# A row scan taken in pairs of rows: convolutions, inverse DFTs and transposes regrouped on TensorE, relu and next_u in opposite group order

**Profiler page.** How to read it: one execution, slowest core, us unless ns; L and a number is a source line. 1 busy time by engine, 2 the same in 40 slices (tenths; PEclk the granted TensorE clock), 3 DMA queues, 4 the chain that set the end, 5 groups by cost and what they waited for, 6 DMA issues and landing times.

```text
span 3984.3 us, 89342 instructions
## 1 busy us (share of the span) xinstructions
PE 3679.7 (92%) x29964; PEld 1878.2 (47%) x29964; DVE 2546.7 (64%) x4789; ACT 1930.8 (48%) x3588; POOL 56.4 (1%) x96
## 2 busy tenths in 40 slices
PE   5888888845759999999999999999999999999998
PEld 1333333335635555555555555555555555555554
DVE  3555555515337777777777777777777777777775
ACT  4555555534524444444444444444444444444444
POOL 1000000000000000000000000000000000000000
PEclk9999999957879999999999999999999999999999
DMA  9999999947877767676767777777777676767774
GB/s 351 345 348 354 346 358 345 322 55 140 184 196 204 204 199 207 199 208 199 208 199 208 199 207 199 204 200 203 202 201 206 198 208 199 208 200 207 200 207 127
DMA packets 1308178, 891.95 MB, mean 224 GB/s; under 512 B 109872, under 2 KB 1223984, under 8 KB 1307824
## 3 DMA queue, kind: packets, MB, share of 16 engines
q1 hardware_dynamic: 1304960, 887.02, 74.8%
q0 software_dynamic: 3120, 3.76, 0.3%
HBM read 584.43 MB, written 306.18 MB: 224 GB/s over the span
## 4 chain that ended last, share of the span: by engine, by line
PE 79%; DMA 11%; SPq 6%; DVE 2%; issue 1%; ACT 0%; ACTq 0%; DVEq 0%
PE ps L562 33%; PE ps L575 13%; PE ps L525 13%; PE ps L538 11%; DMA arena<-in_x_dram 10%; PE ps L408 7%; SPq L252 2%; SPq L287 1%; SPq L303 1%; SPq L321 1%; PE ps L497 1%; SPq L264 1%; PE ps L480 1%; DMA row_spectra<-arena 1%; DVE arena L756 1%
## 5 line engine op out<-in xcount | busy, mean ns | idle before, releaser
L562 PE MATMUL ps<-arena,conv_w 64*64 64x512 f32 x12288 | 1417.2, 588 | 1.6 <-issue 1.0
L676 ACT ACTIVATE arena<-ps,bias 128x512 f32<-128x512 f32 x1024 | 688.0, 687 | 1439.1 <-DVE arena L908 1436.8
L908 DVE SCALAR_TENSOR_TENSOR arena<-ps,neg_bias,arena 128x512 f32<-128x512 f32 x1022 | 720.2, 746 | 639.1 <-PE ps L562 639.1
L562 PEld LDWEIGHTS ps<-arena,conv_w 64*64 64x64 f32 x12288 | 481.4, 132 | 839.5 <-issue 834.6
L685 ACT ACTIVATE arena<-ps,norm 128x512 f32<-128x512 f32 x1024 | 737.0, 774 | 54.3 <-PE ps L538 54.2
L922 DVE TENSOR_TENSOR arena<-ps,arena 128x512 f32<-128x512 f32 x1024 | 654.3, 680 | 3.3 <-PE ps L575 3.3
L575 PEld LDWEIGHTS ps<-tables,arena 128*128 128x128 f32 x4096 | 438.5, 141 | 416.7 <-issue 416.0
L408 PE MATMUL ps<-arena,tables 128*64 128x512 f32 x2048 | 507.4, 648 | 128.3 <-DMA arena<-in_x_dram 128.3
L525 PE MATMUL ps<-arena,tables 64*64 64x512 f32 x4096 | 562.4, 619 | 39.5 <-DVE arena L900 36.8
L630 ACT ACTIVATE arena<-arena 128x512 f32<-128x512 f32 x640 | 409.3, 644 | 353.7 <-DMA arena<-in_x_dram 344.3
L575 PE MATMUL ps<-tables,arena 128*128 128x128 f32 x4096 | 559.5, 280 | 0.4 <-DVE arena L922 0.4
(11 more groups left out here) (69 smaller groups left out, 897.9 us busy)
## 6 DMA issues: line engine op xcount, KB each, us to landing
arena<-in_x_dram SPq DMA_DIRECT2D x256, 1024.0 KB, 9.6
arena<-in_x_dram SPq DMA_DIRECT2D x1024, 256.0 KB, 4.5
out_dram<-arena SPq DMA_DIRECT2D x1024, 256.0 KB, 3.5
row_spectra<-arena SPq DMA_DIRECT2D x16, 2048.0 KB, 22.1
arena<-row_spectra SPq DMA_DIRECT2D x128, 256.0 KB, 3.5
arena<-in_L_conv_W_dram SPq DMA_DIRECT2D x32, 128.0 KB, 4.3
arena<-modes_out SPq DMA_DIRECT2D x32, 128.0 KB, 4.2
modes_out<-arena SPq DMA_DIRECT2D x8, 256.0 KB, 6.2
```

Of the source, the lines that this page charges most:

```text
L562: last = nc.tensor.matmul(ps[4 + g][to:to + 64, :], conv[rows, m, :], moving(g, m)[rows], start=(m == 0), stop=(m == 2))
L676: nc.scalar.activation(r[g][t_slot % 2], ps[4 + g][:, :], ACT.Relu, bias=bias[:, 0:1]).then_inc(r_done, 1)
L908: nc.vector.scalar_tensor_tensor(u[g][:, :, :, 1:P + 1], ps[4 + g][:, :].rearrange("p (a q j) -> p a q j", a=2, q=2), neg_bias[:, 0:1], gx ...
```

**Old kernel.**

| | before |
|---|---|
| median of 3 runs | 3990.07 us |
| the profiled execution: own time, span | 3985.97 us, 3984.3 us |
| granted TensorE clock over the span; in 2000 to 3000 us | 0.959; 1.00 |
| busy in 2000 to 3000 us: PE, DVE, ACT | 1000.0, 720.1, 487.9 us |
| DMA engines busy in 2000 to 3000 us | 71% |
| one instruction in the scan: convolve (L562), transposes (L575, L538), column_idft (L525) | 588, 280, 273, 615 ns |
| next_u (L908), relu (L676), normalise (L685), add_r (L922) | 746, 687, 774, 680 ns |
| add_y: group 0 (L897); group 1 in two halves (L899, L900) | 692; 414 each ns |

**Reference program.**

```python
x = x + _L0_conv_ref(_gn(x), L0_conv_W)     # _gn: group norm, 16 groups of 2 channels
x = x + _L1_conv_ref(_gn(x), L1_conv_w, L1_conv_b)

# L0: xf = rfft2(x); low = xf[:, :32, :32, :]; irfft2(pad(einsum('bxyc,xycd->bxyd', low, W)))
# L1: rows = transpose(x, (1, 0, 2, 3))
def step(carry, row):
    x = row + carry
    r = relu(conv_row(x) + b)               # 5 taps along the width, 32 -> 32 channels
    return (r, r)
```

**Modification.** TensorE takes two rows in one step: convolve(t), column_idft(t+8), column_idft(t+9), convolve(t+1), transpose_r(t), transpose_x1(t+6), transpose_r(t+1), transpose_x1(t+7). The PSUM banks outside the convolution are shared: 0/1 hold the even inverse DFTs and the odd transpose_r, 2/3 the odd inverse DFTs and the even transpose_x1, 6/7 the even transpose_r and the odd transpose_x1, and each wait is set by what last used the banks. relu takes group 1 first and then group 0, which also waits for next_u of group 0; next_u takes group 0 first and then group 1, which also waits for relu of group 1. convolve waits for both relus of the row before at its start. VectorE's order is next_u(t), add_y(t+8), add_y(t+9), next_u(t+1), add_r(t), add_r(t+1). transpose_r(t) comes in the step of row t rather than in the one behind.

```diff
...
             def column_idft(n, c, slot, q):
                 if q == 0:
                     pe.wait_ge(vc_in[slot % 4], 16 * (slot // 4 + 1) + 4 * (c - slot))
-                wait(pe, x1_done, 2 * n)
+                first = 0 if q % 2 == 0 else 2
+                if isinstance(n, int) and n <= 8:
+                    if q % 2 == 0 or n == 3:
+                        wait(pe, x1_done, 2 * n - 2)
+                    else:
+                        wait(pe, gx_done, 2 * (n - 5) + 2)
+                elif q % 2 == 0:
+                    pe.wait_ge(out_done, 2 * (n - 8))
+                else:
+                    pe.wait_ge(gx_done, 2 * (n - 5) + 2)
                 pe.sem_inc(idft_begun, 1)
                 for half in range(2):
                     for g in range(G):
                         rows = slice(64 * g, 64 * g + 64)
...
-            def transpose_x1(n, slot, pair, k):
-                wait(pe, gx_done, 2 * (n - 1) + k + 1)
-                g, a = divmod(pair, 2)
-                if k == 1 and g == 1:
-                    a = 1 - a
-                for h in range(k, CH, 2):
-                    for qh in range(2):
-                        at = P * (2 * (h // 2) + qh)
-                        last = nc.tensor.transpose(ps[2 + k][:, at:at + P],
-                                                   x1[slot][:, g, h, qh, 2 * a:2 * a + 2, :].rearrange("p b n -> p (b n)"),
-                                                   ident)
-                last.then_inc(t_done, 1)
+            def transpose_x1(n, slot, pair):
+                if pair % 2 == 0:
+                    first = 2
+                    if isinstance(n, int) and n + 3 >= H:
+                        pe.wait_ge(x1_done, 2 * H)
+                        pe.wait_ge(gx_done, 2 * (n - 2) + 2)
+                    else:
+                        pe.wait_ge(x1_done, 2 * n + 8)
+                else:
+                    first = 6
+                    if isinstance(n, int) and n < 7:
+                        wait(pe, gx_done, 2 * (n - 2) + 2)
+                    else:
+                        pe.wait_ge(out_done, 2 * (n - 7) + 2)
+                g, a0 = divmod(pair, 2)
+                for k in range(2):
+                    a = 1 - a0 if k == 1 and g == 1 else a0
+                    for h in range(k, CH, 2):
+                        for qh in range(2):
+                            at = P * (2 * (h // 2) + qh)
+                            last = nc.tensor.transpose(ps[first + k][:, at:at + P],
+                                                       x1[slot][:, g, h, qh, 2 * a:2 * a + 2, :]
+                                                       .rearrange("p b n -> p (b n)"), ident)
+                    last.then_inc(t_done, 1)
             def moving(g, m):
                 if m == 1:
@@ -548,12 +571,11 @@
             def convolve(t):
                 pe.wait_ge(u_done, 2 * t + 1)
-                wait(pe, r_done, 2 * t - 1)
+                wait(pe, r_done, 2 * t)
...
                         if m == 0 and g == 1:
                             pe.wait_ge(u_done, 2 * t + 2)
-                            wait(pe, r_done, 2 * t)
...
-            def transpose_r(t, t_slot, g):
-                pe.wait_ge(r_done, 2 * t + g + 1)
-                wait(pe, out_done, 2 * (t - 1) + g + 1)
-                order = -1 if g == 1 and t_slot % 2 == 0 else 1
-                bank = ps[6 + g][:, :].rearrange("p (a b q n) -> p a b q n", a=2, b=2, q=2)
-                for a in range(2):
-                    for qh in range(2):
-                        at = P * (2 * a + qh)
-                        last = nc.tensor.transpose(bank[:, a, ::order, qh, :], r[g][t_slot % 2][:, at:at + P], ident)
-                last.then_inc(rt_done, 1)
-
-            def prep_t(n, s):
-                slot, pair = s // 4, s % 4
-                if pair == 0:
-                    pe.wait_ge(x1_done, 2 * n + 8)
-                for k in range(2):
-                    transpose_x1(n, slot % 4, pair, k)
+            def transpose_r(t, t_slot):
+                known = isinstance(t, int)
+                pe.wait_ge(r_done, 2 * t + 2)
+                if t_slot % 2 == 0:
+                    first = 6
+                    if known and t + 5 >= H:
+                        pe.wait_ge(out_done, 2 * (t - 2) + 2)
+                    else:
+                        pe.wait_ge(gx_done, 2 * (t + 5) + 2)
+                else:
+                    first = 0
+                    if known and t + 7 >= H:
+                        pe.wait_ge(out_done, 2 * (t - 2) + 2)
+                    else:
+                        pe.wait_ge(x1_done, 2 * (t + 7) + 2)
+                for g in range(G):
+                    order = -1 if g == 1 and t_slot % 2 == 0 else 1
+                    bank = ps[first + g][:, :].rearrange("p (a b q n) -> p a b q n", a=2, b=2, q=2)
+                    for a in range(2):
+                        for qh in range(2):
+                            at = P * (2 * a + qh)
+                            last = nc.tensor.transpose(bank[:, a, ::order, qh, :], r[g][t_slot % 2][:, at:at + P], ident)
+                    last.then_inc(rt_done, 1)
...
             def steps(it):
                 known = isinstance(it, int)
-                for s in range(STEPS):
+                for s in range(0, STEPS, 2):
                     t = STEPS * it + s
-                    slot, q = (s + 9) // 4, (s + 9) % 4
+                    slot, q = (s + 8) // 4, (s + 8) % 4
                     convolve(t)
-                    if not (known and t == 0):
-                        for g in range(G):
-                            transpose_r(t - 1, s + STEPS - 1, g)
-                    if not (known and t + 5 >= H):
-                        prep_t(t + 5, s + 5)
-                    if not (known and t + 9 >= H):
-                        column_idft(t + 9, 4 * it + slot, slot, q)
+                    if not (known and t + 8 >= H):
+                        column_idft(t + 8, 4 * it + slot, slot, q)
+                        column_idft(t + 9, 4 * it + slot, slot, q + 1)
+                    convolve(t + 1)
+                    transpose_r(t, s)
+                    if not (known and t + 6 >= H):
+                        transpose_x1(t + 6, (s + 6) // 4 % 4, (s + 6) % 4)
+                    transpose_r(t + 1, s + 1)
+                    if not (known and t + 6 >= H):
+                        transpose_x1(t + 7, (s + 7) // 4 % 4, (s + 7) % 4)
...
             def relu(t, t_slot, g):
-                if isinstance(t, int) and t == H - 1:
-                    act.wait_ge(conv_done, 2 * t + g + 1)
-                else:
-
-                    act.wait_ge(u_done, 2 * t + g + 3)
+                act.wait_ge(conv_done, 2 * t + g + 1)
+                if g == 0 and not (isinstance(t, int) and t == H - 1):
+                    act.wait_ge(u_done, 2 * t + 3)
                 wait(act, rt_done, 2 * (t - 2) + g + 1)
                 nc.scalar.activation(r[g][t_slot % 2], ps[4 + g][:, :], ACT.Relu, bias=bias[:, 0:1]).then_inc(r_done, 1)
@@ -682,23 +711,26 @@
                 for k in range(2):
                     x = 1 if k == 1 and pair >= 2 else 0
                     act.wait_ge(t_done, 2 * n + k + 1)
-                    nc.scalar.activation(gx[slot % 2][:, pair, k::2], ps[2 + k][:, :].rearrange("p (h n) -> p h n", h=2),
+                    bank = ps[(2 if pair % 2 == 0 else 6) + k]
+                    nc.scalar.activation(gx[slot % 2][:, pair, k::2], bank[:, :].rearrange("p (h n) -> p h n", h=2),
                                          ACT.Identity, scale=norm[:, 0, x, pair:pair + 1],
                                          bias=norm[:, 1, x, pair:pair + 1]).then_inc(gx_done, 1)
...
             def steps(it):
                 known = isinstance(it, int)
-                for s in range(STEPS):
+                for s in range(0, STEPS, 2):
                     t = STEPS * it + s
-                    relu(t, s, 0)
-                    relu(t, s, 1)
-                    if not (known and t + 5 >= H):
-                        normalise(t + 5, s + 5)
+                    for row in range(2):
+                        relu(t + row, s + row, 1)
+                        relu(t + row, s + row, 0)
+                    if not (known and t + 6 >= H):
+                        normalise(t + 6, s + 6)
+                        normalise(t + 7, s + 7)
...
                 src = x_in[slot % 2][:, BG * g:BG * (g + 1), :, C * q:C * (q + 1)].rearrange("p b h c -> p h b c")
                 dst = x1[slot % 4][:, g, :, q // 2, :, C * (q % 2):C * (q % 2) + C]
-                y = ps[g][:, :].rearrange("p (b h c) -> p h b c", b=BG, h=CH)
+                y = ps[2 * (q % 2) + g][:, :].rearrange("p (b h c) -> p h b c", b=BG, h=CH)
                 if g == 0:
                     nc.vector.tensor_tensor(dst, y, src, ALU.add).then_inc(x1_done, 1)
                 else:
@@ -903,6 +935,8 @@
                 slot, row = (s + 1) // 4, (s + 1) % 4
```

(45 more changed lines are left out.)

**Estimate beforehand.** It took TensorE to bound the scan at 11.00 us a pair; 1.94 + 2.76 + 3.35 + 0.97 + 2.76 = 11.78 us, 0.78 more, times 256 is 200 us, taken as 190. Forecast 4180 us, range 4080 to 4240.

**Effect.** Run time went up by 2.2%.

The kernel took 4076.43 us after the change (median of 4 runs, 4075.08 to 4081.68) against 3989.25 us before on the same chip: a ratio of 1.0218, 95% interval 1.0201 to 1.0236. It is 87 us slower.

The account below looks back on a forecast made before the run.

Parts of the forecast that it names:

- TensorE bounds the scan: In the scan: TensorE starts a convolution every 5.50 us and never idles, so two rows take 11.00 us.
- The forecast's chain to the second convolution: From the first convolution's end: 0.5 group 1 done, two relus 1.34, hand-over 0.1; second convolution starts at 1.94 us.
- The transpose of x1 of the odd row waits for the first row's residual adds: Second x1 transpose, banks 6 and 7: the adds hold it until 3.35 us, though TensorE could reach it at about 2.75.
- Group 1 of a convolution is released one group of matmuls, 0.43 us, after group 0: At each convolution's end: group 1 estimated released 0.43 us later, entered as 0.5 us after that end.
- two chains: First convolution's end to the second convolution, 1.94 us; second one's end to the second x1 transpose, 3.35 us.
- only 0.78 us lost: Per pair of rows: 11.78 us, 0.78 above before; times 256 is 200 us.
- A convolution takes 2.76 us and transposes 0.97: Terms of the pair's sum: each of two convolutions 2.76 us, the transposes behind the residual adds 0.97 us.
- the lesser case: Group 1 released at 0.1 instead of 0.5 us: about 11.2 us a pair, or 50 us slower.
- the chain behind the second convolution: Second convolution's end to second x1 transpose: group 1's release, relu 0.67, next_u 0.70, two adds 1.28, two hand-overs 0.1 each.
- Fewer changes between 64-row and 128-row weights: On TensorE: half of the changes from 64-row to 128-row weights disappear, estimated at 0.1 us per pair, 26 us in all.
- From 200 us to 190: Total for the 256 pairs: the sum gave 200 us added; the forecast then took 190 us.
- The forecast's own two terms: Over 256 pairs: 200 us added by the longer pair, 26 us saved by fewer weight-shape changes.

**Why the prediction had the direction right and the size wrong.**

The forecast was 4180 us, in a range from 4080 to 4240; measured were 4076. The direction came out right. The main cause of the 87 us is two waits of TensorE for ScalarE and VectorE in each pair of rows: the second convolution of a pair waits for both relus of the first row and its group 1 for next_u of group 1, and the second row's transpose of x1 waits for the first row's residual adds. They cost 0.64 us a pair, against 0.31 us that the regrouped stream saves; that is 0.33 us net, as measured (11.32 against 10.99 us). With VectorE's order changed, so that the first row's residual adds come ahead of next_u of group 1, the kernel took 3995 us; with the even rows' relus halved 4026 us; with both 3941 us, against 3992 us for the kernel before. So of the 0.64 us, 0.53 us are shown by runs: without the second wait and with the first one shortened, the loss of 2.2% is a gain of 1.2%. The other 0.12 us is read from the trace, as the rest of the first wait that halved relus leave.

- *TensorE bounds the scan, and the gap between the two convolutions of a pair becomes too short for next_u and two relus.* Right, but barely: with the relus halved the second convolution starts 2.63 + 1.71 = 4.34 us after the first, or 1.53 us behind the profile's end of the first; with whole relus it starts 1.61 us behind it. The forecast's chain to the second convolution ended with the two relus. It left out that group 1 of that convolution also waits for next_u of group 1, behind relu of group 1: in the trace group 1 starts 0.19 us after group 0 for it and stays behind. The wait costs 0.31 us a pair, 0.08 ahead of the second convolution and 0.23 inside it (2.92 against 2.69 us); halving the relus gave back 0.20.
- *The transpose of x1 of the odd row waits for the first row's residual adds, behind relu and next_u of group 1.* Right, and by a little the larger of the two: 0.33 us a pair, shown by the reordering that took it away and nothing else.
- *Group 1 of a convolution is released one group of matmuls, 0.43 us, after group 0, and so 0.5 us after the convolution's end.* This is the step that failed. It takes the two groups as computed one after the other. They run side by side, on two of the four 64x64 tiles each: the last matmul instructions of both start within 0.02 us, and the semaphore that releases the other engines is raised 0.06 us apart in an undisturbed convolution (2.82 and 2.88 us after its start) and 0.19 us apart in the one behind the wait. With relu and next_u in the old group order, where group 1 has to start 0.61 us late, its release is 0.61 us late too. The 0.5 us stood in two chains. From the first convolution's end to the second convolution 1.61 us were measured instead of 1.94; from the second one's end to the odd transpose of x1 2.83 instead of 3.35. That is 0.85 us too much, in a pair of which the forecast called only 0.78 us lost.
- *A convolution takes 2.76 us and transposes 0.97.* Slightly low: the convolution behind a wait took 2.97 us by its row, the undisturbed one 2.81, the transposes behind a wait 1.02. Together 0.31 us in the other direction. The sum with measured terms, 1.61 + 2.97 + 2.83 + 1.02 + 2.81 = 11.24 us, is the pair shown; the mean is 11.32.
- *With group 1 released at 0.1 us the pair takes 11.2 us and the kernel 50 us more.* This was written as the lesser case and was the nearer one, with 50 us where 87 were measured. That it meets the 11.24 us of the pair shown is in part luck: it has 2.95 us for the chain behind the second convolution (measured 2.83) and 2.76 us for that convolution (measured 2.97). A row spoke for it: before the change, VectorE's next_u of group 0 starts 0.15 us after the end of the whole convolution, so group 0 is not seen early at all.
- *Fewer changes between 64-row and 128-row weights save 0.1 us a pair, 26 us in all.* Too small: it counted only the end of a convolution. A change costs on both of its sides. From 64-row to 128-row weights, 0.52 us pass from the last matmul instruction of the convolution to the transposes instead of 0.41, and the first transposes take 0.93 us instead of 0.87. From 128-row to 64-row weights the transposes take 0.97 us instead of 0.87, and the first round behind them 0.48 us instead of 0.43. That is about 0.15 us for each change. The pair has two instead of four, which saves 0.31 us, and this agrees with 10.99 - 0.31 = 10.68 us, the 10.80 us of the pair with both edits less the 0.12 us that are left of the first wait. The Trainium skill (TensorEngine Tiling (Array Packing), Key Properties) has it that a change of the tiling mode drains TensorE; the trace agrees in that the first weight load behind a change starts only with the first matmul (both at 2514.22 us in the kernel after), where between transposes it is 0.11 us ahead of it (2515.04 and 2515.15 us).
- *From 200 us to 190.* The forecast's own two terms, 200 us added and 26 us saved, make 174 us; it took 190 and gives no reason. This is the smaller part of the miss.
- *relu and next_u in opposite order.* The forecast took it only as part of the chains. It was worth 0.27 us a pair: in the old order the grouped kernel took 4148 us.

Open: what next_u of group 1 alone costs. That group 1 starts 0.16 us behind its end, on the mean, holds in the kernel after the change and in the three runs that keep its opposite order (0.16 us in each). It moved with it when the relus were halved. But no run took only this wait away.

**What to carry to other kernels.**

Before work is regrouped on the engine that bounds a loop, add up the chain of the other engines between two dependent uses of it, hand-overs included, and compare it with the work that is left in between: here TensorE had work for 1.53 us behind the first convolution's end against a chain of 1.61, where before the change 2.8 us of other work covered it. Do it for each part of the dependent work that waits on its own: with the relus halved the gap was gone, yet group 1 of the convolution still started 0.08 us late for next_u of group 1, and the convolution was 0.12 us too long. Then look at the order on the helping engine, not only on the bounding one: moving two residual adds ahead of one operation gave back 81 of the 87 us. Measure such stalls by distances between starts on TensorE and by waits of its weight loads; its busy time stayed at 99 to 100% in kernels that differ by 200 us.

**What the runs showed of the hardware.**

- Matmuls with 64x64 weights ran four at a time, and each group of images kept its two tiles. The first row is the last round of an undisturbed convolution in the kernel before: four instructions of 0.59 us, all within 0.61. The other two are the first round of the second convolution in the kernel after, in the windows 2511.2 to 2511.35 and 2511.35 to 2511.5: first two instructions, then four, and the second two end 0.17 us later.

```profile
2504.53 0.61 PE L562 MATMUL ps<-arena,conv_w 64*64 64x512 f32 x4
```

```profile
2511.32 0.65 PE L584 MATMUL ps<-arena,conv_w 64*64 64x512 f32 x2
```

```profile
2511.32 0.82 PE L584 MATMUL ps<-arena,conv_w 64*64 64x512 f32 x4
```

- The two groups of a convolution were therefore released nearly together: 0.06 us apart when undisturbed, 0.19 us behind the wait, 0.61 us where group 1 had to start 0.61 us late. VectorE and ScalarE started on them 2.84 to 3.01 us after the convolution's start.
- A wait on TensorE costs more than its gap: the work that starts behind it is longer as well. Eight transposes took 1.02 instead of 0.97 us: their first weight load starts with the first matmul instead of 0.11 us ahead, and the second matmul follows after 0.165 us instead of 0.109. A convolution took 2.92 instead of 2.69 us, as half of its tiles started 0.19 us late and stayed late.
- A change between 64-row and 128-row weights cost about 0.15 us, about two thirds of it in front of the change and the rest behind.
- The last rows show the chain without the cover of transpose_x1. First the kernel before, then the one after; both are TensorE's timeline.

```profile
3959.41 3.46 PE L562 MATMUL ps<-arena,conv_w 64*64 64x512 f32 x24
3962.79 1.09 PE L575 MATMUL ps<-tables,arena 128*128 128x128 f32 x8
3963.82 3.46 PE L562 MATMUL ps<-arena,conv_w 64*64 64x512 f32 x24
```

```profile
4045.28 2.81 PE L584 MATMUL ps<-arena,conv_w 64*64 64x512 f32 x24
4049.75 2.95 PE L584 MATMUL ps<-arena,conv_w 64*64 64x512 f32 x24 [1.66 <-DVE arena L942]
4052.64 1.09 PE L610 MATMUL ps<-tables,arena 128*128 128x128 f32 x8
4054.16 1.09 PE L610 MATMUL ps<-tables,arena 128*128 128x128 f32 x8 [0.44 <-ACT arena L705]
4055.18 2.81 PE L584 MATMUL ps<-arena,conv_w 64*64 64x512 f32 x24
```

Before, a row takes 4.41 us; after, a pair takes 9.90. With nothing between the convolutions the second one starts 4.47 us after the first, only 0.04 us later than in the middle of the scan with two inverse DFTs in between (2.63 + 1.80 = 4.43): this is about the chain's own length, and it bounds the first half of the pair in both.
